# GNN kernel, attention pass: 113 groups of edge records spread over 208 groups instead of the first 150

**Profile.** How to read it: one execution, slowest core, us unless ns; L and a number is a source line. 1 busy time by engine, 2 the same in 40 slices (tenths; PEclk the granted TensorE clock), 3 DMA queues, 4 the chain that set the end, 5 groups by cost and what they waited for, 6 DMA issues and landing times. The chain is left out here.

```text
span 14989.2 us, 394332 instructions
## 1 busy us (share of the span) xinstructions
PE 11280.1 (75%) x124067; PEld 10165.1 (68%) x124067; DVE 9775.6 (65%) x18585; ACT 5829.8 (39%) x11169; POOL 9901.5 (66%) x10022
## 2 busy tenths in 40 slices
PE   0366666666846687878789979988997998899485
PEld 0244444566835687878678868877886887888485
DVE  8777777544699523232377777777787777777524
ACT  0000000112246555555445545544554554455354
POOL 0377777677258575757467767776776776777474
PEclk9877776555567899999899989999998999999798
DMA  3122222222247665656444434434443443454363
GB/s 113 35 56 57 56 57 56 59 62 63 60 160 251 205 198 168 198 169 199 144 118 131 131 81 131 130 94 120 130 131 81 131 131 93 121 132 130 106 199 119
DMA packets 1281251, 1800.75 MB, mean 120 GB/s; under 512 B 558054, under 2 KB 817510, under 8 KB 1279974
## 3 DMA queue, kind: packets, MB, share of 16 engines
q1 hardware_dynamic: 978113, 1423.30, 30.5%
q0 software_dynamic: 296960, 327.11, 10.9%
q10 hardware_dynamic: 5040, 35.13, 0.6%
HBM read 1475.83 MB, written 308.76 MB: 119 GB/s over the span
## 5 line engine op out<-in xcount | busy, mean ns | idle before, releaser
L1181 POOL DMA_INDIRECT rows_buf<-feature_table,idx_buf x4320 | 4513.2, 1045 | 1409.9 <-issue 1116.1
L881 POOL DMA_INDIRECT rows_buf<-feature_parts,idx_buf x2176 | 2057.3, 945 | 944.2 <-issue 381.1
L920 ACT ACTIVATE sums_space<-banks 128x384 bf16<-128x384 f32 x3920 | 1661.3, 450 | 1268.2 <-PE banks L937 1234.5
L937 PE MATMUL banks<-table_parts,tmp 128*128 128x192 bf16 x13720 | 1783.5, 247 | 381.6 <-DMA tmp<-one_hots 381.3
L735 POOL DMA_INDIRECT rows_buf<-attention_table,idx_buf x1664 | 1572.2, 945 | 554.1 <-issue 554.1
L1271 PE MATMUL banks<-attr_buf,params 128*128 128x256 f32 x5660 | 1593.8, 405 | 299.3 <-DMA attr_buf<-cell_attr 167.0
L950 PE MATMUL banks<-sums_space,tmp 128*128 128x192 bf16 x13720 | 1778.9, 247 | 0.0
L1233 ACT ACTIVATE sums_space<-onehot 128x448 bf16<-128x448 f32 (+1 forms) x1415 | 845.1, 597 | 2381.0 <-DVE onehot L1369 1006.1
L1283 PEld LDWEIGHTS banks<-params,hidden 128*128 128x128 f32 x11320 | 1518.8, 195 | 200.2 <-issue 10.6
L1283 PE MATMUL banks<-params,hidden 128*128 128x128 f32 x11320 | 1520.5, 278 | 0.0
L937 PEld LDWEIGHTS banks<-table_parts,tmp 128*128 128x128 fp8e4 x13720 | 1193.7, 98 | 407.4 <-issue 405.4
(11 more groups left out here) (395 smaller groups left out, 20142.5 us busy)
## 6 DMA issues: line engine op xcount, KB each, us to landing
tmp<-one_hots SPq DMA_DIRECT2D x1855, 448.0 KB
attr_buf<-cell_attr SPq DMA_DIRECT2D x875, 128.0 KB
one_hots<-tmp SPq DMA_DIRECT2D x245, 448.0 KB
attr_buf<-attr SPq DMA_DIRECT2D x653, 128.0 KB, 2.1
rows_buf<-feature_table,idx_buf POOLq DMA_INDIRECT x4320
gathered_rows<-rows_buf SPq DMA_DIRECT2D x208, 272.0 KB, 2.1
rows_buf<-gathered_rows SPq DMA_DIRECT2D x208, 272.0 KB
rows_buf<-feature_parts,idx_buf POOLq DMA_INDIRECT x2176
```

The costliest lines, as they stand in the source:

```text
L881: pool.indirect_dma_start(out=far_rows[:, u, t, :], out_offset=None, in_=table3, in_offset=bass.IndirectOffsetOnAxis(ap=idx_buf[:, u, t:t ...
L920: act.activation(cell_rows[:, q, 0:width], bank[q][:, 0:width], ACT.Copy).then_inc(s_cells_sb, 1)
L937: ins = pe.matmul(bank[q][:, j % 2 * 3 * D:(j % 2 + 1) * 3 * D], src_cells[:, k, j, side * P:(side + 1) * P], table_parts[:, 2 * (k * CELL ...
L1181: pool.indirect_dma_start(out=edge_rows[:, u, t, :], out_offset=None, in_=table, in_offset=bass.IndirectOffsetOnAxis(ap=idx_buf[:, u, t:t ...
```

**Starting point.**

| | us |
|---|---|
| median of 3 runs | 14988.83 (14986.62 to 15009.47) |
| profiled execution | 14990.94 |
| its span, first to last instruction | 14989.2 |
| busy: PE, DVE, ACT, POOL | 11280.1, 9775.6, 5829.8, 9901.5 |
| mean granted clock of TensorE | 0.855 of 2.4 GHz |

**Computes.**

```python
def _L0_gnn_ref(x, edge_index, W, att_src, att_dst, bias, gamma, beta):
    ...
    h = (x @ W).reshape(n, HEADS, CH)
    a_src = jnp.einsum('nhc,hc->nh', h, att_src)
    a_dst = jnp.einsum('nhc,hc->nh', h, att_dst)
    e = jax.nn.leaky_relu(a_src[src] + a_dst[dst], NEG_SLOPE)
    m = jax.ops.segment_max(e, dst, num_segments=n)
    e = jnp.exp(e - m[dst])
    s = jax.ops.segment_sum(e, dst, num_segments=n)
    alpha = e / (s[dst] + 1e-16)
    out = jax.ops.segment_sum(h[src] * alpha[:, :, None], dst, num_segments=n)
    ...
def _L2_gnn_ref(x, edge_index, edge_attr, ...):
    for l in range(W1.shape[0]):
        h = _leaky(x @ W1[l] + b1[l]) @ W2[l] + b2[l]
        e = _leaky(edge_attr @ We1[l] + be1[l]) @ We2[l] + be2[l]
        agg = jax.ops.segment_sum(h[src] * e * dot_scale[l], dst, num_segments=n)
        ...
```

**Modification.** The 113 records are dealt out over 51 of the 52 turns. MORE = 113 - 2 - 2 x 51 = 9 turns have three records each as before, in slots 0, 1 and 2. The other 42 turns have two each, after their first and third group, in slots 0 and 1. FIRST_PAIR = 11 is the stretch's offset in the numbering of the records (turn i has records 2i + 11 and 2i + 12). A record in the new loop reuses the slot of the record two before, so SP's wait before the load of attributes is for record n - 2 (n + 2) instead of n - 3 (n + 1), in all turns. POOL gets a second loop with two records a turn, and its closing waits count the uses of each slot: 51, 52 and 10. Work of the groups, scatters, sizes and all else stay.

```diff
-            THIRDS = (LATE_FROM - 2) // 3
-            assert THIRDS * 3 + 2 == LATE_FROM and THIRDS < ITER - 1
+            MORE = LATE_FROM - 2 - 2 * (ITER - 1)
+            assert 0 < MORE < ITER - 1
+            FIRST_PAIR = 2 + MORE
 
             def each_group_beside(engine, body, record):
 
                 for n in range(2):
                     record(n, n + 1, None)
-                with engine.Fori(0, THIRDS) as i:
+                with engine.Fori(0, MORE) as i:
                     for u in range(U):
                         body(i * U + u, i, u, U)
                         if u < 3:
                             record(i * 3 + (u + 2), u, i + (u > 0))
-                with engine.Fori(THIRDS, ITER - 1) as i:
+                with engine.Fori(MORE, ITER - 1) as i:
                     for u in range(U):
                         body(i * U + u, i, u, U)
+                        if u % 2 == 0:
+                            record(i * 2 + (FIRST_PAIR + u // 2), u // 2, i + u // 2)
                 for u in range(U):
                     body((ITER - 1) * U + u, ITER - 1, u, U - 1 - u)
@@ SP @@
                 def record(n, slot, used):
-                    sp.wait_ge(s_tr, n + 1)
+                    sp.wait_ge(s_tr, n + 2)
                     sp.dma_start(attr_buf[:, slot, :, :].rearrange("p a e -> p (a e)"), of_group(attr, n)).then_inc(s_spill[slot], 16)
@@ POOL @@
                 for n in range(2):
                     record(n, n + 1)
-                with pool.Fori(0, THIRDS) as i:
+                with pool.Fori(0, MORE) as i:
                     for k in range(3):
                         record(i * 3 + (k + 2), k)
-                for slot in range(3):
-                    pool.wait_ge(s_rows[slot], (THIRDS + (slot > 0)) * 16 * G)
+                with pool.Fori(MORE, ITER - 1) as i:
+                    for k in range(2):
+                        record(i * 2 + (FIRST_PAIR + k), k)
+                for slot, uses in enumerate((ITER - 1, ITER, MORE + 1)):
+                    pool.wait_ge(s_rows[slot], uses * 16 * G)
```

**Predicted.** POOL's unbroken row of scatters was taken as the bound. The next stage would start at 3888.1 instead of 4126.2, 238.1 us less; with 3 of stretch 235, so 14988.8 - 235 = 14754 us, range 14738 to 14805.

**Effect.** Faster: a run takes 1.5% less time than it did.

The changed kernel takes 14761.31 us (median of 4 runs, 14750.52 to 14765.37), beside 14987.85 us before (median of 4 runs taken with them). The ratio is 0.9848, with a 95% interval of 0.9837 to 0.986. The forecast was 14754, the range 14738 to 14805.

The account below looks back on a forecast made before the run.

Parts of the forecast that it names:

- The bound: Attention pass: POOL's scatters set the pace, 10.32 us for two groups and a record, PE close behind at 9.68.
- POOL's row: POOL's 904 scatters in the pass: one unbroken row of 1165.7 us, 890.6 busy and 275.1 of issue, plus 3 of stretch.
- the prediction's second way of counting: Check on the pass's gain: 56 groups less of 4.49 us are 251, less the last 3 or 4 without scatters beside them.
- First scatter: Start of POOL's scatters in the pass: expected at 2718 us of the execution, as before.
- the waits that the change adds: SP's loads behind its later wait: costed at nothing; in the first 9 turns up to 4.5 us late, 40 at most.
- The sign of the stretch: Scatters beside more VectorE work in the pass: expected to lengthen by 3 us in all, between nothing and 5.3.
- The end: End of the pass: last scatter lands at 3886.4 us, next stage starts 1.7 us after VectorE's last addition, at 3888.1.
- VectorE's wait: VectorE waiting for a landed slot: under 200 us in the whole pass, some 0.6 us a pair in the new loop.
- PE's chain binding: Rival, new loop: PE sets the pace at 10.90 us a pair, 49 us more, 14803 us; chance 0.09.
- Scatters at 1045 ns: Rival, POOL's scatters: they stretch to the hybrid pass's 1045 ns, 54 us more, 14805 us; chance 0.06.
- The starved ring: Rival, new loop: two slots leave POOL without records, 13.5 us a pair in place of 10.3, 15020 us; chance 0.03.
- No use in spreading: Rival, groups beside POOL: something other than POOL limits them, so no change, 14989 us; chance 0.02.

Follow-up runs that it names:

- e5: The changed kernel with 4 of the 8 scatters of each record left out: pass 1028.6 us, against 1199.5 with all of them.
- e7: The changed kernel with 23 turns of three records, 21 of two and 7 of none: pass 1310.5 us, against 1199.5.
- e1: The kernel before with one edit, SP waiting for s_tr at n + 2 instead of n + 1: pass 1427.8 us, against 1427.0.
- e2: The changed kernel with SP waiting at n + 1 in three-record turns and n + 2 in two-record turns: pass 1192.3 us, ratio 0.9844 to the kernel before.
- e8: The changed kernel with a turn's two records behind its first and second group instead of first and third: pass 1204.4 us, against 1199.5.
- e12: e2 with the first two records prepared before the first three groups, and three slots kept in two-record turns: 14908.75 us, ratio 0.9934 to the kernel before.

**Why the prediction was right, and where its steps were off.**

**The bound** was named rightly: POOL's row of scatters is the same before and after and now spans the pass (e5, e7), and PE is next at 1029 us. The one-hots came 5.16 us apart in the new loop, as forecast. The last record of the kernel before stands after group 146 (third group of turn 36) and not after 149; now it stands after 202, so 56 groups moved beside POOL, as the prediction's second way of counting has it. The forecast for the pass was 1192.0 us (3891.1 - 2699.1), measured were 1199.5. The 7.5 us are the sum of three steps:

- *First scatter*, taken as unmoved: +4.5 us. The step that failed is the one on the waits that the change adds. It followed SP's later wait through the turns and not through the start, where `s_tr` begins at 3 and the third load of attributes now waits for PE (e1, e2). In the turns it was nearly right: one late load of 2.8 to 3.4 us in each of eight turns, where 4.5 was the upper end, and hidden; that SP's loads would be late for nobody did not hold.
- *POOL's row*, forecast 1168.7 (1165.7 and 3 of stretch): 1163.7, 5.1 us less. The sign of the stretch was wrong. Busy time fell from 890.6 to 881.0 us, since what stretches is the message product at a certain place against the scatters (13.7 us before, 2.6 after), not the amount of VectorE's work, and that the new order misses it so often was luck; issue rose from 275.1 to 282.6 by the five holes, which the step that gave the second loop a cost of 0 to 2 us had not foreseen.
- *The end*: 4.0 us from POOL's last issue to the next stage (2.3 for the landing and 1.7 for the barrier), measured 12.1. The step took the 1.67 us behind VectorE's last addition as the cost of the end, whoever is last. POOL has a drain of its own, and it was under cover before.

The mechanism was right, and so is most of the 227.6 us. That the pass is off by 7.5 us and not by 12.6 is owed to the row, which made up for 5.1 us of two costs that had been overlooked.

**VectorE's wait** for a landed slot fell to 262.0 us, not under 200: 91.6 in the first nine turns as forecast, but 2.0 us a pair in the long loop instead of 0.6. I had let VectorE take PE's 9.68 us for two groups; it needs about 8, and PE works off the rest behind it. That costs nothing. The next stage began 3903.65 us into the execution, not 3888 to 3891; 5.1 us of that lie ahead of the pass.

**The rivals.** PE's chain binding: refuted by e5. Scatters at 1045 ns: refuted, 975. The starved ring: refuted by the change and by e8, which took away a part of its margin. No use in spreading: refuted by the result. The clock stayed at 0.50, as said.

**What to carry to other kernels.**

When a change moves work until two engines end together, look at what the engine that used to finish early does after its last instruction: its drain was free and becomes the end. A later wait in a queue is to be followed through the start of the loop as well, where counters begin at a preset value and nothing is queued yet. An overlap is no cause: the stretched scatters overlapped five instructions of VectorE in nearly all cases, and only the one whose end stood at a fixed distance from theirs, and kept it when it was cut in two, was it.

**What was not expected of the hardware.**

A message product with both operands in SBUF (692 ns) holds an indirect DMA whose issue begins between 0.05 and 0.55 us after its start; the issue then ends 0.84 us after the product, up to 0.5 us late. A one-hot product of 1.22 us with one operand in PSUM does not. The drain of POOL behind scatters took 5.28, 5.94 or 9.20 us. In the loops with two records a turn POOL stood for 1.4 us more than usual at each 112th scatter, in the middle of a record; in the kernel before and in e12 it did not. And an edit of one stage made five untouched passes of another some 30 us longer each (e12), which a forecast from the rows of the edited stage can't see.
